# An audio tower on one core: the loop written out, and ScalarE's absolute value in the rounding of the FP4 step

**Profile.** The page is one execution under the profiler, slowest core; times in us unless marked ns, Lnnn a source line. Parts: engine busy times, 40 slices in busy tenths (PEclk is TensorE's granted clock), DMA queues, the critical chain, the costliest instruction groups (busy, mean ns, idle before and its releaser), DMA issues.

```text
span 1215.7 us, 20262 instructions
## 1 busy us (share of the span) xinstructions
PE 1073.8 (88%) x6408; PEld 778.5 (64%) x6408; DVE 1037.5 (85%) x1978; ACT 973.4 (80%) x1479; POOL 533.0 (44%) x276
## 2 busy tenths in 40 slices
PE   0899999999999889998899998999799999997554
PEld 0656676777766667776676665766577776664444
DVE  5033999999999959998699977999699999999984
ACT  1367999999999959997799968999599999997632
POOL 0022454555454534544355433554345454554431
PEclk9897999999999979998899978999699999998777
DMA  1000001020101111020101101111010201111111
GB/s 45 26 25 8 17 29 61 23 66 18 59 29 57 34 33 41 26 64 19 57 27 42 38 21 54 33 57 33 17 58 19 65 23 32 33 32 32 32 32 48
DMA packets 49288, 44.52 MB, mean 37 GB/s; under 512 B 3459, under 2 KB 49158, under 8 KB 49158
## 3 DMA queue, kind: packets, MB, share of 16 engines
q1 hardware_dynamic: 49158, 42.95, 11.2%
HBM read 12.27 MB, written 30.67 MB: 35 GB/s over the span
## 4 chain that ended last, share of the span: by engine, by line
PE 47%; ACT 23%; issue 16%; DVE 9%; POOL 2%; DMA 1%; SPq 1%; ACTq 1%; DVEq 0%; POOLq 0%
PE work L441 12%; PE work L450 10%; PE hbank L421 7%; PE work L464 5%; PE hbank L392 4%; PE work L461 4%; ACT centred L603 3%; ACT out_sb L622 2%; ACT ga L595 2%; ACT L595 2%; ACT L578 2%; ACT quant_t L610 2%; ACT L585 2%; DMA raw<-x_dram 1%; ACT squares L565 1%
## 5 line engine op out<-in xcount | busy, mean ns | idle before, releaser
L1012 POOL TENSOR_TENSOR rstd<-var_eps,minus_half 117x4 f32<-117x4 f32 x64 | 122.7, 1918 | 353.7 <-DVE var_eps L845 353.7
L441 PE MATMUL work<-frames_t,w_centred 128*128 128x468 f32 x512 | 256.1, 626 | 17.7 <-ACT gx L578 16.2
L450 PE MATMUL work<-normed,gate_w 128*128 128x468 f32 x512 | 247.5, 588 | 18.4 <-ACT gx L578 13.3
L1018 POOL TENSOR_TENSOR scaled<-centred,factor 117x1024 f32<-117x1024 f32 x64 | 173.3, 2708 | 88.5 <-DVE factor L875 88.5
L461 PEld LDWEIGHTS work<-w_mean,frames_t 128*117 128x117 f32 x1024 | 145.1, 193 | 78.8 <-issue 77.5
L1005 POOL TENSOR_TENSOR ratio<-cum 128x936 f32<-128x936 f32 x64 | 146.0, 2282 | 72.2 <-DVE cum L793 72.2
L421 PE MATMUL hbank<-f_hi,quant_t 128*117 128x256 f32 x512 | 150.8, 327 | 14.4 <-ACT quant_t L610 14.2
L991 POOL TENSOR_TENSOR rstd<-var,minus_half 117x4 f32<-117x4 f32 x64 | 89.1, 1392 | 152.1 <-DVE var L774 139.6
L441 PEld LDWEIGHTS work<-frames_t,w_centred 128*128 128x128 f32 x512 | 96.6, 207 | 85.3 <-issue 64.4
L464 PE MATMUL work<-inv_d_col,squares 128*117 128x1 f32 x1024 | 146.6, 247 | 0.0
L461 PE MATMUL work<-w_mean,frames_t 128*117 128x1 f32 x1024 | 134.2, 235 | 13.3 <-issue 11.4
(11 more groups left out here) (116 smaller groups left out, 2241.8 us busy)
## 6 DMA issues: line engine op xcount, KB each, us to landing
out_dram<-out_sb SPq DMA_DIRECT2D x64, 468.0 KB
raw<-x_dram SPq DMA_DIRECT2D x16, 708.0 KB
gx<-L_tok_W_dram SPq DMA_DIRECT2D x1, 256.0 KB
gx<-L_ffn_weight_dram SPq DMA_DIRECT2D x1, 256.0 KB
gate_w<-L_attn_ig_w_dram SPq DMA_DIRECT2D x8, 4.0 KB, 1.7
gate_w<-L_attn_ag_w_dram SPq DMA_DIRECT2D x8, 4.0 KB, 1.6
ident<-ident_dram SPq DMA_DIRECT2D x1, 64.0 KB
tmp_small<-hann_dram SPq DMA_DIRECT2D x1, 1.0 KB
```

The lines of the kernel that those rows point to most:

```text
L441: last = mm(o[:, 0:UNIT], w_centred[:, k, m * P:(m + 1) * P], frames_t[:, q % 2, :, 2 * k:2 * k + UNIT // 2], start=(k == 0), stop=(k == 1))
L450: mm(o[:, 0:UNIT], gate_w[:, g, k, :], normed[:, row.parity, k, u * UNIT:(u + 1) * UNIT], start=True, stop=True).then_inc(signal, 1)
L1012: g.tensor_tensor(rstd2[:, :], var_eps[:, :], minus_half[0:TILE, :], ALU.pow).then_inc(rstd2_done, 1)
L1018: g.tensor_tensor(scaled.rearrange("p t (b c) -> p (t b) c", c=BW), centred.rearrange("p t (b c) -> p (t b) c", c=BW), factor[:, :].unsque ...
```

**Timings so far.**

- Median of 3 runs: 1215.77 us (1212.51 to 1220.29)
- Profiled execution, its own time: 1217.46 us
- Profiled execution, span of the core: 1215.7 us
- TensorE (PE) busy: 1073.8 us, 88% of the span
- VectorE (DVE) busy: 1037.5 us, 85%
- ScalarE (ACT) busy: 973.4 us, 80%
- GpSimd (POOL) busy: 533.0 us, 44%
- Chain that ended last, by engine: PE 47%, ACT 23%, issue 16%, DVE 9%
- Mean granted TensorE clock: 0.933 of full speed

**Reference program.**

```
h = frames(x) * hanning @ W + b                      # 16 signals, 1872 frames, 256 features
h = h + rglru(layernorm(h))                          # sigmoid gates, decay, running sums over frames
y = layernorm(h)
h = h + mxfp4(y) @ mxfp4(weight).T + bias

def _fp4_round(a):                                   # inside mxfp4, on abs(xs) clipped to 0..6
    e = clip(floor(log2(max(a, TINY))), 0.0, 2.0)
    step = exp2(e - 1.0)
    return round(a / step) * step
```

**Modification.** The loop goes: `steps` calls `body` for all 20 steps, so every wait value is a constant. In the rounding, VectorE's `round_bits` (mask and set bits, 117 x 1024) goes; ScalarE's `round_size` computes the absolute value times 2^22 into `magic`, and VectorE's `round_magic` limits that from below and above, in place. `RING` and the order of all five engines are new: the store of a unit stands at lag 12 instead of 15, and most other lags are 1 to 3 smaller. The functions of the other tasks are as before.

```diff
 RING = [
...
+    ("gate1", 2, 2, 0), ("gate2", 1, 2, 1), ("proj0", 0, 1, 2), ("quant", 3, 4, 0), ("proj1", 0, 1, 1),
...
-        LOOP_FROM, LOOP_TO = 6, BATCH
-
-        def steps(eng, body, last=LAST):
-
-            for i in range(LOOP_FROM):
-                body(Row(i // 2, i % 2))
-            with eng.Fori(LOOP_FROM // 2, LOOP_TO // 2, 1) as half:
-                body(Row(half, 0))
-                body(Row(half, 1))
-            for i in range(LOOP_TO, last + 1):
-                body(Row(i // 2, i % 2))
+
+        def steps(body):
+
+            for i in range(LAST + 1):
+                body(Row(i))
...
@@ SyncE, body
+                    at(12, store)
                     if q == 0:
                         at(0, load)
-                    at(15, store)
...
@@ ScalarE
+            def round_size(row, q):
+                n = row.v * UNITS + q
+                act.wait_ge(scaled_done, n + 1)
+                wait(act, integer_done, n)
+                f(magic[:, :, :], scaled[:, :, :], ACT.Abs, scale=TWO_22).then_inc(size_done, 1)
...
+                    at(2, audio_copy)
+                    if q == 0:
+                        at(8, multiplier, 0)
                     elif q == 1:
-                        at(9, decay_squared, 0, 0)
-                        at(8, sigmoid, 0)
+                        at(9, decay_squared, 1, 0)
+                        at(9, decay_ratio, 1, 0)
+                    at(11, round_size)
...
@@ VectorE
-            def round_bits(row, q):
-                dve.wait_ge(scaled_done, row.v * UNITS + q + 1)
-                v.tensor_scalar(shifted.bitcast(I32)[:, :, :], scaled.bitcast(I32)[:, :, :], STEP_MASK,
-                                HALF_BIT, ALU.bitwise_and, ALU.bitwise_or).then_inc(bits_done, 1)
-
             def round_magic(row, q):
-                dve.wait_ge(bits_done, row.v * UNITS + q + 1)
-                v.tensor_scalar(magic[:, :, :], shifted[:, :, :], 1.5, TWO_22, ALU.max,
-                                ALU.mult).then_inc(magic_done, 1)
+                dve.wait_ge(size_done, row.v * UNITS + q + 1)
+                v.tensor_scalar(magic[:, :, :], magic[:, :, :], 1.5 * TWO_22, 6.0 * TWO_22, ALU.max,
+                                ALU.min).then_inc(magic_done, 1)
...
```

More of the change, by code:

```diff
@@ L72, with __init__ @@
 RING = [
-    ("proj0", 2, 2, 0), ("quant", 1, 4, 1), ("proj1", 2, 2, 2), ("audio", 3, 2, 0), ("rstd", 1, 2, 1),
[6 rows of a table removed]
-    ("proj0", 1, 1, 0), ("quant", 0, 3, 1), ("proj1", 1, 1, 2), ("audio", 2, 1, 0), ("rstd", 0, 1, 1),
-    ("gate1", 3, 2, 2), ("gate0", 3, 2, 0), ("gate2", 3, 2, 1), ("gate3", 2, 2, 2),
[8 rows of a table added]
 ]
 ROTATING, BANKS = 3, 4
-PER_BANK = [sum(1 for _e in RING if _e[3] == _n) for _n in range(ROTATING)]
 class Row:
-    def __init__(self, half, parity):
-        self.half, self.parity = half, parity
-        self.fixed = isinstance(half, int)
+    def __init__(self, v):
+        self.v, self.half, self.parity = v, v // 2, v % 2
     def back(self, n):
[L95 to L104, removed]
+        return Row(self.v - n)
 def ring_index(what, n):
@@ L118, in bank_use @@
     bank = RING[idx][3]
-    step = row.back(-RING[idx][2])
+    step = row.v + RING[idx][2]
     def here(i, upto):
         return sum(1 for _, _, back, b in RING[:upto] if b == bank and 0 <= i - back < BATCH)
[L124 to L128, removed]
+    return sum(here(i, len(RING)) for i in range(step)) + here(step, idx + 1)
 def program(nc, x, tok_w, tok_b, a_param, ig_w, ig_b, ag_w, ag_b, ffn_w, ffn_b, delta_w, delta_act,
@@ L253, in program @@
         scaled_done = sem("scaled_done")
-        bits_done = sem("bits_done")
+        size_done = sem("size_done")
         magic_done = sem("magic_done")
@@ L285, in unit @@
             row = step.back(rows)
-            return (row, u) if row.runs(0, BATCH - 1) else None
+            return (row, u) if 0 <= row.v < BATCH else None
         def spot(step, q):
@@ L297, in wait @@
         def wait(eng, semaphore, value):
-            if isinstance(value, int) and value <= 0:
-                return
-            eng.wait_ge(semaphore, value)
+            if value > 0:
+                eng.wait_ge(semaphore, value)
         def wait_taken(eng, row, what, n):
@@ L332, in load @@
                 src = bass.AP(x.tensor, row.v * SAMPLES, [[P, ROWS], [P * (ROWS - 1), 8], [1, 192]])
-                if row.runs(2, BATCH):
+                if row.v >= 2:
                     wait_taken(sp, row.back(2), "audio", UNITS - 1)
@@ L346, in body @@
                     at = spot(step, q)
+                    at(12, store)
                     if q == 0:
                         at(0, load)
-                    at(15, store)
-            steps(sp, body)
+            steps(body)
             for parity in range(2):
@@ L481, in body @@
                     at = spot(step, q)
-                    if q == 1:
-                        at(9, gate, 3)
-                    at(7, stats, 1)
+                    if q == 0:
+                        at(6, gate, 1)
+                    at(5, stats, 1)
                     if q == 2:
[L486 to L490, removed]
@@ L491, in body @@
-                    at(6, project, 1)
-                    for part in range(2):
[L493 to L500, removed]
+                        for part in range(2, 4):
+                            at(7, gate, part)
+                    elif q == 3:
+                        at(6, gate, 1)
+                        at(6, gate, 3)
+                        at(8, gate, 0)
@@ new lines, in body @@
+                    at(5, stats, 2)
+                    if q == 0:
+                        at(7, gate, 2)
+                    elif q == 1:
+                        at(6, gate, 1)
+                    at(4, project, 0)
+                    at(5, stats, 3)
+                    at(13, turn_quant)
+                    at(13, bias, 1)
+                    at(12, bias, 0)
+                    at(4, project, 1)
+                    for part in range(2):
+                        at(13, feed_forward, part)
@@ L501, in body @@
+                    at(3, audio)
+                    at(5, spread_rstd)
+                    for part in range(2):
+                        at(11, turn_h2, part)
+                    at(4, stats, 0)
                     if q == 0:
-                        at(8, gate, 0)
+                        at(6, gate, 3)
+                        at(6, gate, 0)
+                        at(6, gate, 2)
                     elif q == 1:
-                        at(8, gate, 2)
+                        at(5, gate, 3)
@@ L505, in body @@
                     elif q == 2:
[L506 to L509, removed]
+                        for part in range(1, 3):
+                            at(6, gate, part)
                     elif q == 3:
[L511 to L523, removed]
@@ L525, in _ @@
-            steps(pe, body)
+                        at(7, gate, 0)
+                        at(6, gate, 0)
+            steps(body)
         @block.scalar
@@ L628, in body @@
                     if q == 0:
[L629 to L634, removed]
-                    elif q == 1:
[L636 to L640, removed]
-                    elif q == 2:
-                        at(8, sigmoid, 1)
-                        at(8, sigmoid, 0)
-                        at(8, sigmoid, 2)
-                        at(7, sigmoid, 3)
-                        at(10, decay_squared, 0, 1)
-                    elif q == 3:
[L648 to L652, removed]
@@ L653, in body @@
-                    for part in range(4):
-                        at(13, centre, part)
-                    at(5, residual, 0)
-                    at(14, copy_quant)
-                    if q == 0:
[L658 to L665, removed]
@@ L666, in body @@
-                    at(4, audio_copy)
+                        at(6, sigmoid, 3)
+                        at(6, sigmoid, 0)
+                    elif q == 2:
+                        at(6, sigmoid, 2)
+                    at(11, centre, 0)
+                    if q == 2:
+                        at(5, sigmoid, 1)
+                    elif q == 3:
+                        at(6, sigmoid, 0)
+                    for part in range(1, 3):
+                        at(11, centre, part)
+                    if q == 0:
+                        at(6, sigmoid, 2)
+                    elif q == 3:
+                        at(6, sigmoid, 2)
@@ new lines, in body @@
+                    at(11, centre, 3)
+                    if q == 0:
+                        at(5, sigmoid, 1)
+                        at(8, decay_squared, 0, 1)
+                    elif q == 1:
+                        at(9, decay_ratio, 0, 0)
+                        at(9, decay_ratio, 0, 1)
+                    elif q == 2:
+                        at(7, sigmoid, 0)
+                        at(5, sigmoid, 3)
+                        at(10, decay_squared, 1, 1)
+                    elif q == 3:
```

(158 more changed lines are left out.)

**Estimate beforehand.** Outside the loop VectorE was taken as the bound, moving to ScalarE with the change. 1216 - 50 (loop) + 25 (stretched middle) - 23 (ends) = 1168 us, with a range of 1130 to 1200.

**Effect.** Run time went down by 4.1%.

| | before | after |
|---|---|---|
| Median | 1215.1 us (4 runs, 1212.5 to 1220.3) | 1166.6 us (4 runs, 1161.3 to 1170.4) |
| Ratio after / before | | 0.959 (95% interval 0.954 to 0.964) |
| Profiled execution, span | 1215.7 us | 1163.4 us |
| Mean granted TensorE clock | 0.933 | 0.949 |

The kernel is faster by 4.1%. First the page of the changed kernel: its busy time for each engine and the chain that ended last.

What follows compares the result with a forecast made beforehand.

Steps and rivals of the forecast that it cites:

- the four returns of the loop: In the loop, all engines stop at each return, some 13 us each; writing it out gives about -50 us.
- a longer program has no price: Written-out loop: the first six rows, already written out, run at full speed, so fetching a longer program costs nothing.
- The new rounding was to stretch the middle by 25 us: Middle rows: ScalarE's load rises by 4.8 us a row, to about 101 in 100; 1 to 3% longer, about +25 us.
- ScalarE's pass: New rounding: 64 passes over 1024 values on ScalarE, estimated at 1.19 us each, +76 us of its work.
- The shorter lags were to win 23 us at the ends: Badly filled start and end: lags up to three quarters shorter, 16 us each, win back about half of 48 us.
- +25 and -23: Two terms of the sum: +25 us for the stretched middle, -23 us for shorter lags at the ends.
- a first term that held: The sum's first change: about -50 us from writing out the loop, whose four dents should go.
- ScalarE's function tables: ScalarE in the new order: by the forecast's count, it changes its function tables as often as before.

**Why the prediction was right on the time, and where two of its terms were not.**

**The main cause: the four returns of the loop.** With nothing but the loop written out, the kernel before took 1156.7 us instead of 1215; with nothing but the loop put back, the changed kernel took 1212.7 instead of 1166.6. The forecast read four stretches in which all engines' busy time drops as the loop's four returns, at some 13 us each and 50 in all. Measured: 572.5 us for the eight rows in which they lie, against 8 x 64.7 = 517.6 for undisturbed ones, so 54.9 us, 13.7 for each return. In one point the mechanism was another: not a stop of all engines at once, but short stops of TensorE (2.8 us), VectorE (1.1) and ScalarE (5.6), one after the other, whose waits add up to 13.3 us on VectorE at the first return. The forecast that a longer program has no price held as well: with only the loop written out, those rows take 64.6 us each.

**The new rounding was to stretch the middle by 25 us, because ScalarE would set the pace: wrong.** ScalarE's pass took 1.07 us and not 1.19 (68 us in all and not 76), and it did fill ScalarE to 98 in 100. But the rows stayed at 64.8 us, against 64.7 for undisturbed rows before. And when ScalarE's pass was left out of the changed kernel, it took 1162.4 us, no change that can be told from noise. The step that failed went from "fullest engine" to "sets the pace": three engines were busy for 95 to 98 us in 100, and taking work from one of them moved nothing. With the old rounding in the new order the kernel took 1202.3 us, so in that order the exchange is a gain of 36 us, where 25 us of loss were forecast.

**The shorter lags were to win 23 us at the ends: wrong.** All but the eight middle rows took 645 us, against 643 before. The start did give 4.6 us, but with the old lags and only the loop written out it gave 4.4 as well, and start and end together took 638 us there. From 50 to 100 us VectorE did 16 us of work, as before (15). At the end the forecast read ScalarE's 35 us of work in the 50 us from 1100 on as poor filling, but VectorE was busy for 47.6 of the same 50. No run changed the lags alone, so why the ends stayed as they were is open.

**What the forecast left out: the price of the new order.** It took the order as free but for the ends. With the old rounding and no loop, the old order takes 1156.7 us and the new one 1202.3. The new rounding returns most of that, so the two parts cancel, and about the gain of the written-out loop is left: 1215 - 58 + 46 - 36 = 1167 (steps from one kernel's median to the next, so they add up by construction). The forecast's +25 and -23 cancelled too, which is why the sum of 1168 us came so near: the time was right by a first term that held and, by luck, two wrong ones of opposite sign.

**On the tables.** The forecast counted as many loads of ScalarE's function tables as before; the traces have 160 before and 163 after, with 64 absolute values among ScalarE's work. The Trainium skill says in "ScalarE: Activation LUTs", section on table sets, that cheap functions such as the absolute value are in every set. The trace agrees: with the pass of absolute values left out there were 163 loads too.

**Open.** What in the new order costs the 46 us isn't settled. One small VectorE operation behind the block maximum takes 580 ns in the mean instead of 330, because one in each row takes 1.42 us and ends with a pass of GpSimd that runs beside it; a scan put between it and the maximum left that (1.67 us), and the kernel became slower (1219.1 us). The banks' ring and TensorE's order changed at the same time and weren't tried apart. The new rounding in the old order wasn't tried either, nor was it settled which engine sets the 64.8 us of a row. Why the first operations behind a return start late isn't shown either.

**What to carry to other kernels.**

Look for dents in the busy time by stretch: if all engines drop together at equal distances, and the first operation of a pass waits for "issue" alone (nothing that the profile shows releases it), write the loop out and time that alone first. When several engines are 95 to 98% busy, an exchange of work between two of them isn't priced by the fullest one, and a new order has a price of its own that has to be measured with the old work in it.

**What the runs showed that was not expected.**

- A return of the loop costs far more than the stop of any one engine: TensorE stopped for 2.8 us, VectorE for 1.1 and ScalarE for 5.6 in two parts, and VectorE lost 13.3 at the first return, as the stops fell at different times and it waited for TensorE and ScalarE one after the other. The Trainium skill gives about 51 to 108 ns for a branch ("Advanced Engine Details and Errata", section on control flow timing); what the engines lose at the loop's return in this trace is ten times that and more, so the branch alone explains little of it. The queues that bring instructions were busier there: 8 packets between 418 and 440 us, against 4 from 380 to 418, and one of 0.02 MB came between 421 and 423 us, within TensorE's stop. That would fit engines that wait for their instructions, but no run shows it.
- The kernel before executes 20,262 instructions, and 19,003 with its loop written out, and the queues that bring instructions moved 1.22 MB instead of 1.58.
- 68 us of work on an engine that is busy for 98 us in 100 can be nearly free: 1166.6 us with ScalarE's pass, 1162.4 without, with overlapping runs.
